# A vision-transformer layer on one core: the search for maxima as a loop over copied query tiles, and its loads first on the sync engine

### What does this kernel compute?

```python
h = h + attn(layernorm(h))       # softmax(q k^T / 4) v over 3138 tokens, 8 heads, rotary q and k, then Wproj
h = h + ffn(layernorm(h))        # one expert of 16 for each image: gate * (x @ We[idx] + be[idx])
```

### What was edited?

On TensorE the 25 query tiles of a head, until now written out one after the other, become a loop of 24 turns and a last tile of its own. The loop's matmul reads its queries from a fixed tile MQ, into which VectorE copies each query tile; a semaphore `m_tile` tells TensorE that the copy is there. VectorE waits for the head's loads itself. On the sync engine the branch that holds `find_maxima` in head 5 goes from behind the loads of the next head's queries and keys to ahead of them.

```diff
--- before.py
+++ after.py
@@ -217,6 +217,7 @@
         QB = sb("QB", [C, CMAX])
         QSH = sb("QSH", [C, CMAX])
         MXC = sb("MXC", [P, NMAX])
+        MQ = sb("MQ", [KR, P])
         MX = sb("MX", [P, NT])
         NM = sb("NM", [P, NT])
         NHL = sb("NHL", [P, SHIFT_ROWS, NT])
@@ -265,6 +266,7 @@
         qk_stored = sem("qk_stored")
 
         m_loaded = sem("m_loaded")
+        m_tile = sem("m_tile")
         m_scored = sem("m_scored")
         m_reduced = sem("m_reduced")
         m_chain = sem("m_chain")
@@ -455,6 +457,9 @@
                 for h in range(HEADS):
                     g = HEADS * b + h
 
+                    if h == 5:
+                        with sp.If(b + (1 - needed) * B < B - 1):
+                            find_maxima(following(b))
                     if h == 7:
                         with sp.If(b > 0):
                             load_expert(b)
@@ -475,9 +480,6 @@
                     if h == 1:
                         with sp.If(b > 0):
                             load_den(previous(b), b, g, 28)
-                    if h == 5:
-                        with sp.If(b + (1 - needed) * B < B - 1):
-                            find_maxima(following(b))
                     if h == 6:
                         with sp.If(b < B - 2):
 
@@ -699,8 +701,11 @@
             def maxima_job(a):
                 with dve.Fori(0, HEADS) as head:
                     n0 = MPI * a + NT * NMAX * head
+                    wait_apart(dve, m_loaded, MLOADS * 16 * (HEADS * a + head + 1), passed)
 
                     def tile(t, r):
+                        nc.vector.tensor_copy(MQ[:, 0:r], QM[:, N - LAST:N] if isinstance(t, int) else QM[:, ds(t * P, P)]
+                                              ).then_inc(m_tile, 1)
                         for c in range(NMAX):
                             dve.wait_ge(m_scored, n0 + NMAX * t + c + 1)
                             nc.vector.tensor_reduce(MXC[0:r, c:c + 1], PO[1][0:r, 0:WMAX], AX.X,
@@ -933,15 +938,17 @@
                     wait_apart(pe, m_loaded, MLOADS * 16 * (HEADS * a + head + 1), passed)
                     n0 = MPI * a + NT * NMAX * head
 
-                    def tile(t, q, r):
+                    def tile(t, r):
+                        wait_apart(pe, m_tile, NT * (HEADS * a + head) + t + 1, passed)
                         for c in range(NMAX):
 
                             pe.wait_ge(m_reduced, n0 + NMAX * t + c + 1)
-                            nc.tensor.matmul(PO[1][0:r, 0:WMAX], q, KM[:, MAX_AT[c]:MAX_AT[c] + WMAX],
+                            nc.tensor.matmul(PO[1][0:r, 0:WMAX], MQ[:, 0:r], KM[:, MAX_AT[c]:MAX_AT[c] + WMAX],
                                              start=True, stop=True).then_inc(m_scored, 1)
 
-                    for t in range(NT):
-                        tile(t, QM[:, t * P:t * P + rows_of(t)], rows_of(t))
+                    with pe.Fori(0, NT - 1) as t:
+                        tile(t, P)
+                    tile(NT - 1, LAST)
 
                 wait_apart(pe, m_reduced, MPI * a + MPI + 1, passed)
 
```

### What did one profiled run look like?

One profiled execution on the slowest core, in us unless ns is written; L12 is line 12 of the kernel. 1 busy time (PEld: TensorE's weight loads), 2 busy tenths in 40 slices (PEclk: granted clock), 3 DMA queues, 4 the chain that ended last, 5 costly groups with the idle time before them and its releaser, 6 DMA issues.

```text
span 5090.9 us, 119898 instructions
## 1 busy us (share of the span) xinstructions
PE 4723.0 (93%) x42756; PEld 2310.9 (45%) x42756; DVE 1300.5 (26%) x2985; ACT 4596.2 (90%) x5018; POOL 45.6 (1%) x76
## 2 busy tenths in 40 slices
PE   3899999999999999999999999999999999999993
PEld 2444444444444444444444444444444444444442
DVE  6104001432114321152212421233211432001125
ACT  0899999999899998999999999999989999899991
POOL 0000000000000000000000000000000000000000
PEclk7999999999999999999999999999999999999996
DMA  4333332342332432332332342433332342332212
GB/s 141 69 57 83 55 49 56 68 109 40 62 74 72 94 53 54 62 86 78 55 74 53 81 93 40 82 61 87 71 60 55 64 115 37 62 61 44 58 29 66
DMA packets 132338, 344.87 MB, mean 68 GB/s; under 512 B 21709, under 2 KB 93848, under 8 KB 118424
## 3 DMA queue, kind: packets, MB, share of 16 engines
q1 hardware_dynamic: 131760, 336.83, 31.8%
HBM read 218.87 MB, written 117.87 MB: 66 GB/s over the span
## 4 chain that ended last, share of the span: by engine, by line
PE 67%; ACT 22%; issue 7%; DVE 3%; ACTq 1%; DMA 1%; SPq 0%; DVEq 0%
PE PO L989 31%; PE S L966 27%; ACT E L555 21%; PE PO L887 2%; PE PO L880 1%; PE PO L925 1%; PE PO L875 1%; PE PO L904 1%; PE PO L878 1%; PE PO L911 1%; DVE DX L728 0%; ACTq L553 0%; ACTq L548 0%; DVE XN L623 0%; DMA QA<-shift_scratch 0%
## 5 line engine op out<-in xcount | busy, mean ns | idle before, releaser
L555 ACT ACTIVATE E<-S 128x1008 f32<-128x1008 f32 x4992 | 4590.0, 1046 | 384.3 <-PE S L966 332.1
L989 PE MATMUL PO<-E,VX 128*32 128x393 f32 (+4 forms) x27136 | 2508.1, 486 | 24.6 <-issue 20.9
L966 PE MATMUL S<-QA,KA 50*128 50x504 f32 (+28 forms) x13120 | 1995.9, 390 | 201.8 <-ACT E L555 96.0
L966 PEld LDWEIGHTS S<-QA,KA 50*128 50x128 f32 x13120 | 1229.4, 185 | 1137.6 <-ACT E L555 819.5
L989 PEld LDWEIGHTS PO<-E,VX 128*32 128x32 f32 x27136 | 767.6, 109 | 1092.5 <-issue 508.0
L790 DVE COPY OB<-PO 128x393 f32<-128x393 f32 x128 | 72.8, 569 | 1343.9 <-PE PO L989 1343.9
L887 PE MATMUL PO<-XNT,WQK 128*128 128x224 f32 x448 | 149.9, 425 | 31.4 <-DVE QB L679 30.8
L679 DVE TENSOR_SCALAR QB<-PO,BQK 128x448 f32<-128x448 f32 (+1 forms) x112 | 76.6, 684 | 349.2 <-PE PO L887 346.1
L728 DVE RECIPROCAL DX<-DX 128x3138 f32<-128x3138 f32 x8 | 158.1, 19765 | 15.3 <-DMA DX<-o_scratch 15.3
L887 PEld LDWEIGHTS PO<-XNT,WQK 128*128 128x128 f32 x448 | 73.3, 201 | 137.8 <-issue 96.7
L751 DVE TENSOR_TENSOR VRES<-PO,H 128x512 f32<-128x512 f32 (+1 forms) x56 | 35.4, 632 | 324.2 <-PE PO L904 324.2
(11 more groups left out here) (80 smaller groups left out, 1172.3 us busy)
## 6 DMA issues: line engine op xcount, KB each, us to landing
QA<-qk_scratch SPq DMA_DIRECT2D x384, 196.1 KB
KA<-qk_scratch SPq DMA_DIRECT2D x384, 196.1 KB
qk_scratch<-PARTS SPq DMA_DIRECT2D x96, 448.0 KB, 3.0
o_scratch<-OB SPq DMA_DIRECT2D x128, 196.5 KB, 2.0
v_scratch<-VRES SPq DMA_DIRECT2D x32, 400.0 KB, 3.1
VH<-v_scratch SPq DMA_DIRECT2D x64, 200.0 KB, 3.0
DX<-o_scratch SPq DMA_DIRECT2D x48, 196.5 KB
PARTS<-o_scratch SPq DMA_DIRECT2D x48, 196.5 KB
```

Source lines behind the costliest of these rows:

```text
L555: nc.scalar.activation(E[:, at:at + UW].rearrange("p (n w) -> p n w", w=BW), S[u % SLOTS][:, :, 0:BW], ACT.Exp, scale=SCALE).then_inc(prob ...
L966: last = nc.tensor.matmul(S[u % SLOTS][0:r, n, at:at + w], KA[par][rows_, kt * P:kt * P + r].bitcast(F32R), QA[par][rows_, q0:q0 + w].bitc ...
L989: last = nc.tensor.matmul(PO[half][32 * j:32 * j + 32, to:to + c1 - c0], VX[par][0:r, kt, :], E[0:r, c0 % EW:c0 % EW + c1 - c0], start=kt ...
```

### How long did it take before?

| what | value |
|---|---|
| time, median of 3 (lowest to highest) | 5090.42 us (5085.23 to 5090.98) |
| profiled execution: its time, its span | 5092.65 us, 5090.9 us |
| TensorE matmul busy | 4723.0 us, 93% |
| ScalarE busy | 4596.2 us, 90% |
| VectorE busy | 1300.5 us, 26% |
| mean granted TensorE clock | 0.973 |
| chain that ended last | PE 67%, ACT 22%, issue 7%, DVE 3% |
| instructions fetched, DMA queue 8 | 6.62 MB |
| activations of line 555 before 524.80 us | 402 of 4992 |

### Faster or slower?

Change in run time: -1.4%.

The change makes the kernel faster: 5016.15 us (5014.63 to 5020.83, 4 runs) against 5090.69 us (5085.23 to 5090.98, 4 runs), a ratio of 0.9858 with a 95% interval of 0.9841 to 0.9875. That is 74.5 us less, more than twice the 32 us that were forecast.

What follows compares the result with a forecast made beforehand. The prediction took the cost of TensorE's skip over the never-run search in head 5 as what matters: 29 us of gaps + 7 for the clock - 4 remaining = 32 us, giving 5058 us, 8 times in 10 within 5036 to 5082.

Steps and rivals of the forecast that it cites:

- The place and the cause of the branch's cost: TensorE's branch around the never-run search, head 5 after group 2: skipping 175 matmuls costs a gap per image, 29 us.
- The size of that term: Head 5's branch over eight images: 29 us of gaps plus 7 for the clock minus 4 remaining, 32 us gained.
- 4 us for what would remain: At head 5's branch after the change: about 0.5 us of each gap stays, minus 4 us.
- The clock's term: Behind head 5's gaps: clock 0.50 for 3.2 to 4 us costs 14 us; ScalarE hides part, so 7 counted.
- nothing else moves: Outside head 5's branch no gain was counted; moved later code appeared only as the way to a slower end.
- The two rivals: For head 5's branch: no change, near 5090 us, chance 0.14; slower through moved later code, 5110 us, chance 0.06.
- any branch costs its gap whatever its length: Rival at head 5's branch: leaving the straight line costs the gap regardless; stays near 5090 us, chance 0.14.
- later code moves: Rival: shortened program shifts later code, gaps stay, one more of 2.8 us in seven images; 5110 us, chance 0.06.
- The sync engine and the copy: Sync engine's branch moves ahead of paced loads with slack, and VectorE's copy never runs: 0 us.

### Why was the prediction wrong?

**What made the kernel faster.** The shorter program on TensorE, which is the engine that waited for its own instructions. With the loop alone, and the sync engine's branch left behind the loads, the kernel took 5019.57 us, as good as the 5016.15 us of the whole change. The whole change gained 49.7 us at the branch itself, in head 5 of all eight images, and 25.9 us in head 7 of images 1 to 6, where nothing was edited.

**The place and the cause of the branch's cost: right.** The prediction said that the search never runs and that skipping it costs a gap for each image, since the skipped block is long. With the loop's tiles written out again, and all else of the change kept, head 5 took 82.4 to 84.6 us, as against 75.1 with the loop. In the trace of before, the instruction fetch that TensorE waits for starts only 1.5 us (image 1) or 1.7 us (image 2) behind the branch. The Trainium skill, in "Runtime: NRT & Kernel Launch", section "Instruction fetch mechanics", says that a taken branch whose target is outside the current two pages forces a fetch of the target's page. The trace agrees for the two long skips of 175 matmuls, written out with and without the copied tiles: a fetch starts within 2 us behind the branch of image 1. A skip of 63 matmuls also cost 4.8 to 6.3 us for each of images 1 to 7, and no run here shows which page its target lay in.

**The size of that term: too small.** The sum counted 29 us of gaps, half of 14 us for the clock, and took off 4 us for what would remain: 32 us. The stretch gave 49.7 us. Nothing remained of the gaps, so the 4 us were wrong. The clock's term was too small twice over. First, the granted clock was 0.50 behind the gaps for 3.4 to 6.4 us in the eight images, where the sum had counted 3.2 to 4 us. From the kernel before (stretch, length, busy by engine, PEclk, DMA share, GB/s; the sum is of all eight stretches):

```profile
530.80:537.20 6.40, 6.40 (x36) 3.64 (x36) 0.00 (x0) 3.56 (x4) 0.00 (x0) 0.50 0.33 65
...
4776.56:4779.97 3.41, 3.41 (x26) 2.06 (x18) 0.00 (x0) 2.32 (x4) 0.00 (x0) 0.50 0.73 231
sum 37.25, PE 37.25 PEld 19.51 DVE 0.41 ACT 22.82 POOL 0.00; mean PE 4.66 PEld 2.44 DVE 0.05 ACT 2.85 POOL 0.00
```

Half of these 37.25 us is 18.6 us, an estimate of what the lower clock cost; with the 29.4 us of gaps in the chain it makes 48.0 of the 49.7 us. Second, halving the term was wrong. ScalarE did not hide the slow stretches; it was busy in them for only 22.82 of the 37.25 us and waited for the rest, while TensorE was busy throughout. With the gap of 6.69 us in image 0 went 9.0 us of head 5's length, and where the chain's gap was 2.7 to 3.1 us, 4.6 to 5.7 us went.

Two readings of rows were off and changed nothing: TensorE stops at 524.09 us, 6.69 us ahead of the scores at 530.78 us (at 522.56 us its last strip of products starts), and the gaps in the chain lie 593 to 614 us apart, not 596 to 612.

**The step that failed outright: nothing else moves.** With the 49.7 us of the branch alone the kernel would have come to about 5041 us, within the stated range; the other 25.9 us took it out. The prediction took the later code as unchanged, and spoke of its shift only as a way to lose time. But the chain of before held a second "issue" piece for each of images 1 to 6, of 2.4 to 3.3 us in head 7, and the sum left it out; no branch of the change lies there. It is a late fetch. Behind a wait for the router, the sync engine issues 15 loads in a burst, and in image 1 the DMA engines are 97% busy with them for 18 us without one packet on the queue that fetches TensorE's instructions. Before, the last fetch came 6.9 us into the head, TensorE issued its last instruction at 32.1 us, 509 recorded instructions on, and stood idle from 32.6 us. After, the last fetch came at 11.1 us, and the next at 31.8 us was in time. With the expert's load put behind the query loads, in the kernel before and with TensorE's program untouched, head 7 fell from 81.9-84.9 to 77.9-78.7 us, and the kernel to 5066.12 us. With the tiles written out, so that the program is a little longer than before's, head 7's gap was gone too. So it takes both the burst and an unlucky place of the fetch; the change mended only the second, and by luck, since nothing in it was aimed at that place.

**The two rivals.** That any branch costs its gap whatever its length fell: with the skip of 14 matmuls TensorE has no idle time at the branch, and head 5 of images 1 to 7 takes 75.1 to 75.2 us. The jump at the end of the loop over images keeps its gap of up to 2.8 us in the chain. That later code moves was true, but it took a gap away where the rival added one.

**The sync engine and the copy: right.** Both were put at 0. Without the sync engine's move the kernel took 5019.57 us, with it 5016.15 us, and their intervals overlap; the copy never runs.

### What carries over to other kernels?

A long block of code that is never executed can cost time where it lies between instructions that are, as the skips of 63 and 175 matmuls did here: keep the body of a rarely taken branch short, as a loop, and look for "issue" gaps behind branches. When a program's length changes, count all "issue" pieces of the chain, not only those at the edit, because later fetches fall elsewhere. A sync engine that waits for one result ahead of paced loads turns them into a burst, and the instruction stream of the busiest engine may be what waits behind it.

### What did the hardware show that was not expected?

- A burst of loads on one DMA queue holds up the instruction fetch on another: 2.44 MB in 18 us at 97% of the 16 engines, and 25.5 us between two fetches, where over the whole run one comes every 12.6 us on average.
- TensorE ran dry 509 to 511 recorded instructions after the start of its last fetch (images 1 to 6 before), about twice the 237 that it runs for each fetch. The Trainium skill, in "Runtime: NRT & Kernel Launch", section "Instruction fetch mechanics", speaks of a buffer refilled in 16 KiB blocks. The packets of 16384 bytes agree. The same section of the Trainium skill gives 128 KiB for this engine's buffer, and further down only two lines of 16 KiB. The trace, in which about two blocks' worth of instructions was all that could run, bears out the two lines and differs from the 128 KiB, and the measurement decides.
- A gap costs more than its own length. Gaps of 2.4 to 3.3 us in head 7 went with 3.5 to 5.6 us of the head's length, and gaps of 2.7 to 3.1 us in the chain in head 5 with 4.6 to 5.7 us. In image 1 of the kernel with a skip of 63 matmuls, TensorE's granted clock was 1.00 in the gap and 0.58, as a mean, over the 4.1 us behind it; in the kernel before it was 0.50 over 3.2 us behind the gap of image 0.
